# Four x1 tiles transposed ahead of the last two sums in a two-layer graph attention kernel

## What was changed

GpSimd waits for the batch's last normalising before it subtracts the next batch's columns. ScalarE prepares the two halves of the next columns apart, with x1 tiles 0 and 1 between them, and does its checks of the adjacency in other places: tiles 4 and 5 as a pair, tiles 6 and 7 inside the heads' loop (batch 0: one after step 21, one after step 28 as before; batch 1: both as a pair after step 12). TensorE transposes x1 tiles 0 and 1 ahead of sum 6 and tiles 2 and 3 ahead of sum 7; then product t is followed by transpose t + 4. VectorE's splits are placed to match.

```diff
@@ -548,6 +548,7 @@
                         finish_last(0)
                     if t == 7:
                         finish_last(1)
+                        pool.wait_ge(x1_ready, (b + 1) * RT)
                         prepare_next(0)
                         prepare_next(1)
 
@@ -653,8 +654,8 @@
                 nc.scalar.activation(edge[:, t, HN:N], adj_cols[:, t, HN:N], ACT.Relu).then_inc(far_edges, 1)
 
             def prepare(b, part):
-                if part == 0:
-                    for half in range(2):
+                if part == 0 or part == 4:
+                    for half in (1,) if part == 4 else (0,) if later(b) else (0, 1):
                         cut = slice(half * HN, (half + 1) * HN)
                         act.wait_ge(x_cols_in[half], b * 16 + 16)
                         if b == 0 and half == 0:
@@ -704,11 +705,17 @@
                     act.drain()
 
 
-                def check_pair(t):
-                    act.wait_ge(adj_in[t], b * 16)
-                    act.wait_ge(adj_in[t + 1], b * 16)
+                def check_pair(t, unused=unused):
+                    if b == 0:
+                        act.wait_ge(near_adj_in[group_of(t)], 16)
+                        act.wait_ge(near_adj_in[group_of(t + 1)], 16)
+                        act.wait_ge(far_adj_in[group_of(t)], 16)
+                        act.wait_ge(far_adj_in[group_of(t + 1)], 16)
+                    else:
+                        act.wait_ge(adj_in[t], b * 16)
+                        act.wait_ge(adj_in[t + 1], b * 16)
                     nc.scalar.activation(unused, adj_cols[:, t:t + 2, :].rearrange("p t n -> p (t n)"), ACT.Relu, bias=minus_one[:],
-                                         accum_out=seen[:, t:t + 1]).then_inc(adj_checked, 1)
+                                         accum_out=seen[:, t:t + 1]).then_inc(adj_checked, 2)
                     act.drain()
 
 
@@ -742,15 +749,6 @@
                         act.wait_ge(constants_in, 48)
                         nc.scalar.activation(W_hi[:, :, 0:D], W_ext[:, :, 0:D], ACT.Copy, scale=SCALE).then_inc(w_split, 1)
                         nc.scalar.activation(W_sq[:, :, 0:D], W_ext[:, :, 0:D], ACT.Square).then_inc(w_squared, 1)
-                prepare_next(0)
-                if closing(b):
-                    check_pair(RT - 4)
-                    check_x()
-                else:
-                    for t in range(RT - 4, RT - 2):
-                        check_adj(t)
-
-
                 def x1_part(t):
                     act.wait_ge(x1_turned, b * RT + t + 1)
                     nc.scalar.activation(x1_hi[:, t].rearrange("p c q -> p (c q)"), ps[:, t % 2, 0:D], ACT.Copy).then_inc(x1_high, 1)
@@ -771,18 +769,24 @@
                     nc.scalar.activation(values[:, t, :, 0:F], product[:, 0:D].rearrange("p (h f) -> p h f", h=H), ACT.Copy, scale=1 / SCALE
                                          ).then_inc(values_taken, 1)
 
-                for t in range(RT + 2):
-                    if t == 2:
-                        for part in range(1, 1 + RT // 2):
-                            finish_last(part)
-                    if t == 2:
-                        check_adj(RT - 2)
-                    if t < RT:
-                        x1_part(t)
-                    if t >= 2:
-                        take_values(t - 2)
-                    if closing(b) and t == 4:
-                        check_adj(RT - 1)
+                if closing(b):
+                    check_pair(RT - 4)
+                prepare_next(0)
+                x1_part(0)
+                x1_part(1)
+                if closing(b):
+                    check_x()
+                prepare_next(4)
+                x1_part(2)
+                x1_part(3)
+                for part in range(1, 1 + RT // 2):
+                    finish_last(part)
+                if not closing(b):
+                    check_pair(RT - 4)
+                for t in range(RT):
+                    take_values(t)
+                    if t + 4 < RT:
+                        x1_part(t + 4)
                 high_rows()
 
 
@@ -844,8 +848,10 @@
                     h, t = n // RT, n % RT
                     if closing(b) and h >= 2 and t == 3:
                         grow_closing(h - 2)
-                    if not closing(b) and n == 28:
-                        check_adj(RT - 1, x1_hi.rearrange('p t c q -> p (t c q)'))
+                    if closing(b) and n == RT + 4:
+                        check_pair(RT - 2, x1_hi.rearrange('p t c q -> p (t c q)'))
+                    if not closing(b) and n in (21, 28):
+                        check_adj(RT - 2 if n == 21 else RT - 1, x1_hi.rearrange('p t c q -> p (t c q)'))
                     if n in (2, 6):
                         copy_src(2 + n // 4)
                     if t == 5 and h + 1 < H:
@@ -1076,20 +1082,20 @@
                         add_up(0)
                     if s - 1 < RT - 1 and not (s == 1 and later(b)):
                         turn(s - 1)
+                    if s == RT:
+                        if b == 0:
+                            square_norms()
+                        turn_x1(0)
+                        turn_x1(1)
                     if s == 2 and later(b) or s >= 3:
                         add_up(s - 2)
-                    if b == 0 and s == RT:
-                        square_norms()
-                    if s >= RT:
-                        for t in (2 * (s - RT), 2 * (s - RT) + 1):
-                            turn_x1(t)
-                            if t >= 2:
-                                value(t - 2)
-                for t in range(RT - 4, RT):
-                    turn_x1(t)
-                    value(t - 2)
-                for t in range(RT - 2, RT):
+                    if s == RT:
+                        turn_x1(2)
+                        turn_x1(3)
+                for t in range(RT):
                     value(t)
+                    if t + 4 < RT:
+                        turn_x1(t + 4)
 
                 def spread(h):
                     if h == 0:
@@ -1420,24 +1426,24 @@
                         square_bias()
                     if b == 0 and s == 6:
                         finish_weights()
-                    if s == RT + 1:
+                    if s == RT:
                         if b == 0:
                             extend_weights()
                         split_x1(0)
                         split_x1(1)
+                split_x1(2)
+                split_x1(3)
+                normalise(RT - 2)
                 take_sum(RT - 1)
-                normalise(RT - 2)
-                split_x1(2)
+                split_x1(4)
                 normalise(RT - 1)
-                split_x1(3)
-                split_x1(4)
+                split_x1(5)
                 finish_last(("normalise", RT // 2))
-                split_x1(5)
+                split_x1(6)
                 finish_last(("normalise", RT // 2 + 1))
-                split_x1(6)
                 prepare_next(0)
+                split_x1(7)
                 finish_last(("normalise", RT // 2 + 2))
-                split_x1(7)
                 prepare_next(6)
                 finish_last(("normalise", RT // 2 + 3))
 
@@ -1554,7 +1560,7 @@
                 for n in range(1, H * RT):
                     make_step(n)
                     h, t = n // RT, n % RT
-                    if n == (RT + 1 if closing(b) else H * RT - 1):
+                    if n == (3 * RT + 1 if closing(b) else H * RT - 1):
                         for at in (slice(0, CHECK_AT[3]), slice(CHECK_AT[8], CHECK_AT[9])):
                             nc.vector.tensor_tensor(worst[:, at], worst[:, at], seen[:, at], ALU.max)
                     if h + 1 < H and t == 2:
```

## What the kernel has to compute

```python
# layer 0: scores of all pairs, picked by edge type, sigmoid, weighted sum, residual, layernorm
e_k   = leaky(einsum('bid,bjd->bij', h * a_k, h))          # k = 0..3
alpha = sigmoid(where(adj == k + 1, e_k, -max))
x1    = layernorm(x + einsum('bij,bjd->bid', alpha, h) + bias)
# layer 1: graph attention with 4 heads of 64, residual, layernorm
Wh    = x1 @ W
e     = leaky(e_src[:, :, None] + e_dst[:, None, :])       # e_src, e_dst from Wh
out   = layernorm(x1 + elu(einsum('bijh,bjhf->bihf', softmax(where(adj > 0, e, -1e9)), Wh)))
```

## Where the time went without the edit

| What | us |
|---|---|
| median of 3 runs (range) | 242.93 (242.24 to 243.07) |
| the profiled execution's own time | 243.71 |
| its span on the slowest core (all cores 238.4 to 241.9) | 241.9 |
| busy: TensorE, VectorE, ScalarE, GpSimd | 203.8, 200.2, 182.7, 46.9 |
| chain that ended last, by engine | VectorE 36%, ScalarE 15%, TensorE 12%, VectorE's queue 11%, issue 11% |

### Its profile

One profiled execution on the slowest core, in us unless ns is written; L12 is line 12 of the kernel. 1 busy time (PEld: TensorE's weight loads), 2 busy tenths in 40 slices (PEclk: granted clock), 3 DMA queues, 4 the chain that ended last, 5 costly groups with the idle time before them and its releaser, 6 DMA issues.

```text
span 241.9 us, 7323 instructions; the slowest of 8 cores (238.4 to 241.9 us)
## 1 busy us (share of the span) xinstructions
PE 203.8 (84%) x3010; PEld 177.8 (73%) x3010; DVE 200.2 (83%) x474; ACT 182.7 (76%) x286; POOL 46.9 (19%) x77
## 2 busy tenths in 40 slices
PE   8597889999698999997999999976999998989200
PEld 8254568798556999997896787765789998989200
DVE  1799998975669998999988789996599999997870
ACT  2578589796357999996798987767589998887070
POOL 2232454542600000000003344654000000000000
PEclk9999999999799999999999999999999999999955
DMA  5999400400986000000200000020200000000014
GB/s 96 310 284 303 144 0 9 168 4 0 265 258 264 3 3 3 3 3 0 91 4 3 0 0 3 0 89 1 87 3 4 3 3 3 3 4 3 3 49 134
DMA packets 7523, 15.77 MB, mean 65 GB/s; under 512 B 795, under 2 KB 3132, under 8 KB 7228
## 3 DMA queue, kind: packets, MB, share of 16 engines
q1 hardware_dynamic: 7068, 14.98, 20.0%
q10 hardware_dynamic: 416, 0.27, 0.3%
HBM read 13.15 MB, written 2.10 MB: 63 GB/s over the span
## 4 chain that ended last, share of the span: by engine, by line
DVE 36%; ACT 15%; PE 12%; DVEq 11%; issue 11%; DMA 6%; SPq 2%; ACTq 2%; POOL 1%; POOLq 1%
DVE weights L1470 7%; DMA adj_cols<-in_adjT_halves 6%; PE ps L1150 4%; ACT alpha L821 4%; PE ps L1066 3%; DVE weights L1465 2%; PE ps L1154 2%; DVE x_rows L1363 2%; DVEq L1568 2%; ACT edge L649 2%; DVE stats L1354 2%; DVE edge_rhs L1497 2%; DVE prod_full L1475 2%; DVE weights L1279 2%; DVEq L1353 2%
## 5 line engine op out<-in xcount | busy, mean ns | idle before, releaser
L1150 PE MATMUL ps<-step_rhs,weights 128*128 128x130 f16 x1024 | 82.5, 219 | 3.6 <-DVE weights L1470 3.5
L1154 PE MATMUL ps<-edge_rhs,edge 128*128 128x65 f16 x768 | 67.2, 193 | 0.0
L1150 PEld LDWEIGHTS ps<-step_rhs,weights 128*128 128x128 f16 x1024 | 63.6, 97 | 4.8 <-DVE weights L1470 2.5
L821 ACT ACTIVATE alpha<-weights,dst_steep 128x1024 bf16<-128x1024 f32 x58 | 62.6, 1137 | 5.8 <-DVE weights L1470 5.2
L1154 PEld LDWEIGHTS ps<-edge_rhs,edge 128*128 128x128 f16 x768 | 58.9, 97 | 0.0
L1039 PE MATMUL ps<-x_parts,weights 128*128 128x256 f16 x384 | 44.5, 272 | 2.7 <-DVE x_rows L1343 1.6
L1039 PEld LDWEIGHTS ps<-x_parts,weights 128*128 128x128 f16 x384 | 36.8, 98 | 7.9 <-issue 1.8
L1470 DVE TENSOR_TENSOR weights<-alpha,edge 128x1024 f16<-128x1024 bf16 x58 | 38.2, 684 | 0.6 <-ACT alpha L821 0.5
L526 POOL TENSOR_TENSOR values<-alpha,values 128x896 f16<-128x896 f32 (+6 forms) x14 | 16.3, 1162 | 89.0 <-ACT alpha L637 74.4
L996 PE MATMUL ps<-cols_hi,gated_hi 128*128 128x512 f16 (+3 forms) x44 | 10.5, 321 | 5.5 <-ACT gated_hi L665 3.0
L1257 DVE TENSOR_TENSOR alpha<-alpha,ps 128x896 f32<-128x896 f32 (+7 forms) x15 | 10.7, 717 | 2.9 <-ACT ps L621 2.7
(11 more groups left out here) (199 smaller groups left out, 389.2 us busy)
## 6 DMA issues: line engine op xcount, KB each, us to landing
adj_cols<-in_adjT SPq DMA_DIRECT2D x9, 512.0 KB, 11.8
adj_cols<-in_adjT_halves SPq DMA_DIRECT2D x6, 512.0 KB, 13.7
x_cols<-in_xT_halves SPq DMA_DIRECT2D x4, 512.0 KB, 5.4
x_rows<-in_x_tiles SPq DMA_DIRECT2D x2, 1024.0 KB, 12.5
out<-prod_leak SPq DMA_DIRECT2D x2, 512.0 KB, 2.8
out<-x_rows SPq DMA_DIRECT2D x3, 256.0 KB, 2.2
adj_cols<-in_adjT_halves SPq DMA_DIRECT2D x2, 256.0 KB, 11.5
W_ext<-in_W SPq DMA_DIRECT2D x1, 256.0 KB, 14.6
```

The lines of the kernel that those rows point to most:

```text
L821: nc.scalar.activation(above[:, k % RING, :], src_all[:, h, :], ACT.Relu, bias=dst_steep[:, t, h:h + 1], scale=STEEP).then_inc(above_ready, 1)
L1150: last = nc.tensor.matmul(bank[:, at:at + 2 * F1], step[:, n % STEPS, own], step_rhs[:, part, j, h, :], start=(h >= 1 and i % 3 == 0 and j ...
L1154: last = nc.tensor.matmul(bank[:, at + F1:at + 2 * F1], edge[:, j, own], edge_rhs[:, part, j, h, :], start=False, stop=(j == RT - 1 and pa ...
```

## Measured

Faster: a run takes 0.65% less time than it did.

The changed kernel takes 241.31 us (median of four runs, 241.04 to 241.91) against 242.81 us in the same comparison: a ratio of 0.9935 with a 95% interval of 0.9911 to 0.9958. It is faster by 0.65%, 1.5 us, about half of the 2.9 us forecast.

The account below looks back on a forecast made before the run. The prediction put batch 0's gain on the chain of waits and took VectorE as scarce in batch 1. 242.9 - 3.3 - 0.4 + 0.5 = 239.7 us; unseen waits made it 240.0, range 238.4 to 242.3.

Parts of the forecast that it names:

- Batch 0: From the first layer's last row sums to the per-head products: last product near 65 to 65.8 us, gaining about 3.3 us.
- The collision of the normalising with GpSimd: Batch 0: VectorE's last normalising takes 2.20 us beside GpSimd's column subtraction, usually 0.38; about 1.8 us is collision, removed by waiting.
- Batch 1's sums and products: VectorE is scarce; transposes 2 and 3 hold up the last sum over 2 us, yet about 0.4 us is gained.
- the shorter tail: Batch 1: it pays for the held-up last sum and the finishing work's earlier wait, leaving about 0.4 us gained.
- the closing work's wait for GpSimd: Batch 1: the finishing work's 0.93 us wait for GpSimd would stand ahead of split 6 instead of behind it.
- The pair check in the heads' loop: ScalarE gets a 1.99 us check where seven activations run back to back for 7.39 us; priced at 0.5 us.
- The check moved in batch 0: An adjacency check moved into the heads' loop in batch 0, priced at nothing.
- The slow case: Batch 1's sum delay over 2 us stays, check costs 1.99 us, batch 0 gains only 1.8: about 244.5 us; slower 0.12.

## Afterwards

### Why the prediction held for the time and missed in batch 1

The main cause of the measured 1.5 us is GpSimd's wait for the last normalising. In the kernel before, the normalising, usually 0.4 us, took 2.20 us beside GpSimd's column subtraction, TensorE waited 1.89 us behind it, and three of eight cores then ran the products below the full clock. With that wait alone added to the kernel before it took 240.99 us; with everything but the wait it took 242.81 us, the time before; with all, 241.31 us. The rest of the change adds nothing to the end: without the wait it gains about 2.4 us in batch 0 on the slowest core of its profile and loses 1.7 us there in batch 1, and by the median no gain is left.

The forecast of 240.0 us had its range wide enough for half the gain. Its four steps came out as follows.

- **Batch 0, forecast as a gain of 3.3 us.** On the slowest cores sum 5 to the exponents went from 22.30 to 18.94 us, 3.4 us. The last sum moved back 0.44 us (forecast 0.5), and the last product ended at 64.86 us (forecast 65 to 65.8). But 1.67 us of this is the clock, which only three cores had lost: on the full-clock cores the stage gained 1.7 us.
- **The collision of the normalising with GpSimd, forecast as removed.** It moved. GpSimd's halves now run beside the splits of the gated columns, which take 1.80 and 2.28 us instead of 0.74 us, and the work behind the last product starts later: last product to exponents went from 3.67 to 4.22 us. By the Trainium skill, page "SBUF — State Buffer", section "Who interferes with whom", a VectorE instruction with two SBUF inputs contends with a GpSimd instruction that reads SBUF, one with at most one SBUF input outside the two-port modes does not, and whoever issues second is blocked. The trace agrees: the gated splits read two SBUF tiles and are held up, the x1 splits, with one input in PSUM, keep their 0.42 us beside the same GpSimd work. The normalising, with one tile as input and that in SBUF, was held up as well (2.20 us).
- **Batch 1's sums and products, forecast as a gain of 0.4 us: the step that failed.** The transposes of x1 tiles 2 and 3 now stand ahead of the last sum, and the forecast saw the sum held up by over 2 us and let the shorter tail pay for it. On full-clock cores that is right (17.14 to 16.51 us from sum 4's taking to the last product). But TensorE stands still for 2.22 us meanwhile, and five of eight cores then ran the last sum at a lower clock, in 4.45 us instead of 2.78 us on the slowest: 17.95 us, a loss of 0.8 us on the core that sets the time. With these two transposes put behind the last sum in batch 1, no core lost the clock in the profile and the kernel took 240.16 us. That this is near the forecast 240.0 us is partly luck, as there batch 1 gained more and the heads' loop lost more than forecast. The forecast also read one order the wrong way round: the closing work's wait for GpSimd stood ahead of split 5 before and stands ahead of split 6 now, one split later (0.93 us then, 1.26 us now).
- **The pair check in the heads' loop, forecast at 0.5 us.** The right mechanism, sized too small: the loop grew by 0.86 us (44.98 to 45.84), and 0.7 us of it went when the check was taken out of the loop. The other 0.16 us stays, behind step 15; its cause is not shown. The check moved in batch 0 cost nothing, as forecast: from its exponents to sum 4 of batch 1 it is 82.0 us before and 82.1 us after.

The measured time lies 1.6 us above the forecast's sum of 239.7 us. By the profiles 1.2 us of that is batch 1's stage (0.8 lost for 0.4 gained) and 0.4 us the heads' loop, against 0.1 us more in batch 0; the rest is within what executions differ by. The slow case that the forecast put at 244.5 us adds up to 245.1 us by its own terms (242.9 - 1.8 + 2 + 1.99); the time stayed well below, as the pair check cost 0.7 us and batch 0 gained 3.4 us.

### What to carry to other kernels

Before work is put ahead of a sum on TensorE, which runs its program in the order written, check that its inputs come without a wait: a wait that the other engines make up for can still cost TensorE its clock, and the slowest core sets the time. When a collision between VectorE and GpSimd is moved by a wait, look at what VectorE will run beside GpSimd instead, and at how long the same instruction takes without GpSimd beside it. Test the parts of a change alone: here one line carried the whole gain.

### What the runs showed of the hardware

A wait on TensorE of about 2 us cost some cores the full clock and left others of the same run untouched: three of eight behind the 1.89 us in batch 0 before, five of eight behind the 2.22 us in batch 1 after, seven of eight when a check delayed the products by a 1.68 us wait soon after one of 1.49 us. No core lost it where the waits of 1.48 and 1.35 us stood with two products between them instead of one, nor behind the single wait of 1.56 us in batch 0 of the kernel without GpSimd's wait. The cost was 1.4 to 1.7 us in the first two cases and 1.0 to 2.5 us in the third, and the granted clock in the windows told it, not the busy time: from 60 to 65 us of the kernel before TensorE is busy for 3.11 us on core 1, at a clock of 0.82, and for 3.11 us on core 3, at 1.00. Which cores lose the clock is not explained by these runs.

The Trainium skill, page "TensorE: Matmul & The Clock Gate", section "HAM oscillation — how this bites in real kernels", tells of a kernel whose tensor engine waits between bursts and begins the next burst throttled. This trace agrees on five of the eight cores: on the slowest the granted clock was 0.71 in the window with the end of the 2.22 us wait and the sum behind it, while three cores kept 1.00 behind the same wait.
